# A selective scan on one core: state halves on the partitions, copies by DMA, decay in PSUM

## The edit

A unit now holds 64 channels x 2 halves of the states on the partitions, for two groups of channels (r) side by side, so that delta and u need only be copied and not spread: DMAs copy each 64-row half of them to both partition halves. B and C are stored to DRAM and come back by DMA, broadcast over 64 partitions for all states. VectorE makes du once for eight units, in PSUM. Decay is written to a ring of three PSUM banks in place of six SBUF buffers. The 0/1 matmuls that spread, the splits into high and low, and their masks are gone. Each unit is summed by two matmuls of 64 output rows in place of four of 32 rows for each pair of units.

```diff
-N_DECAY = 6
+N_DECAY = 3
+SUM_LAG = 3
-SPREAD_AHEAD = 4
...
+        scratch = nc.dram_tensor("bc_rows_dram", (B, 2 * NS, L), F32, kind="Internal").ap()
-        decay = sb("decay", [P, N_DECAY, 2, L])
-        dec_ps = [... psum_tensor(f"dec_ps{i}", [P, 2, L], F32) for i in range(2)]
-        drv_ps = [... psum_tensor(f"drv_ps{i}", [P, 2, L], F32) for i in range(2)]
+        du_ps = ... psum_tensor("du_ps", [P, 2, L], F32)
+        decay = [... psum_tensor(f"decay{i}", [P, 2, L], F32) for i in range(N_DECAY)]
...
# SyncE, per batch
+  dup_u:     for half in range(2): for r in range(2):
+                 sp.dma_start(u_d[64 * half:64 * half + 64, b % 2, r::2], u[64 * r:64 * r + 64, b % 3])
+  dup_delta: the same, delta_d <- delta
+  bc:        sp.dma_start(scratch[b], bc_rows[:]).then_inc(bc_stored[b], 16)
+             sp.wait_ge(bc_stored[b], 16)
+             for half in range(2):
+                 sp.dma_start(bc_all[64 * half:64 * half + 64, b % 2], rows[None].broadcast_to([64, 2, NH, L]))
...
# ScalarE
-  act.activation(decay[:, n % N_DECAY, half, 1:L], dec_ps[n % 2][:, half, 1:L], ACT.Exp, scale=a_neg[:, col:col + 1])
+  act.activation(decay[n % N_DECAY][:, r, 1:L], delta_d[:, b % 2, 2 * c + r, 1:L], ACT.Exp,
+                 scale=a_neg[:, 2 * c + r, np:np + 1])
-  "halves": act.activation(delta_h / du_h / du_parts, ..., ACT.Copy)
-  "bc":     act.activation(bc[:, b % 2], bank[:], ACT.Copy)
...
# VectorE
+  du_of(b, c), every 8 units:
+      dve.tensor_tensor(du_ps[:], delta_d[:, b % 2, 2 * c:2 * c + 2], u_d[:, b % 2, 2 * c:2 * c + 2], ALU.mult)
-  dve.tensor_tensor(drive[:, n % N_DRIVE], drv_ps[n % 2][:], bc[:, b % 2, 0:1].broadcast_to([P, 2, L]), ALU.mult)
+  dve.tensor_tensor(drive[:, n % N_DRIVE], du_ps[:], bc_all[:, b % 2, 0, np][:, None].broadcast_to([P, 2, L]), ALU.mult)
   dve.tensor_tensor_scan(state[:, n % N_STATE],
-                         decay[:, n % N_DECAY],
+                         decay[n % N_DECAY][:],
                          drive[:, n % N_DRIVE], 0.0, ALU.mult, ALU.add)
-  bc_parts high and low; "halves": dve.tensor_tensor(delta_h / du_h / du_parts low half, ALU.subtract)
+  dve.tensor_copy(bc_rows[:], bank[0:2 * NS, 0])
...
# TensorE
-  spread(n, delta_h, dec_ps), spread(n, du_h, drv_ps): 2 matmuls of 128x256 each, per unit
-  for quad in range(4): pe.matmul(y_ps[32 * quad:32 * quad + 32, c], gather[:, r], prod[...])      # per 2 units
+  for r in range(2):    pe.matmul(y_ps[64 * r:64 * r + 64, c], gather[:], prod[:, n % N_PROD, r])  # per unit
```

More of the change, by code:

```diff
@@ L22 @@
 C = D_IN // P
[L23 to L27, removed]
+HALF = P // 2
+NH = NS // 2
+UNITS = C * NH
 KB = D_IN // P
@@ L113 @@
 ]
-HOLD = {1: 1, 2: 1, 3: 2, 4: 1}
 ENGINES = {"T": "tensor", "A": "scalar", "V": "vector", "G": "gpsimd", "S": "sync"}
 def order():
-    steps = [((T, A), ("load",)), ((G,), ("masks",)), ((T, A), ("context", 0)), (ALL, ("taps",)), ((A,), ("masks",))]
+    steps = [((T, A), ("load",)), ((G, V), ("masks",)), ((T, A), ("context", 0)), ((T, V), ("taps",)), ((A,), ("masks",))]
     steps += [((T,), ("conv", 0, q)) for q in range(4)]
[L124 to L127, removed]
+    steps += [((T, V), ("project",)), ((A,), ("gate_in", 0)), ((S,), ("dup_u", 0)), ((T, V), ("x_dbl", 0)), ((S,), ("bc", 0)),
+              ((T, A), ("step", 0)), ((T, A), ("context", 1)), *(((T,), ("conv", 1, q)) for q in range(4)),
+              ((A, V), ("softplus", 0)), ((A,), ("tables",)), ((V,), ("delta", 0)), ((S,), ("dup_delta", 0)),
+              ((A, V), ("ahead",))]
     at = {n: [] for n in range(B * UNITS)}
@@ L140, in order @@
     return steps
[L143 to L158, removed]
 def banks(steps):
@@ L168, in banks @@
             continue
-        if kind in ("x_dbl", "bc") and s[1] == 0:
+        if kind == "x_dbl" and s[1] == 0:
             keys, bank = [s], 1
@@ L172, in banks @@
             keys, bank = [s[:2]], WORK if kind == "context" else WORK + 4
-        elif kind in ("context", "x_dbl", "step", "bc") or (kind == "conv" and s[2] == 0):
+        elif kind in ("context", "x_dbl", "step") or (kind == "conv" and s[2] == 0):
             keys, bank = [s[:2] if kind == "conv" else s], 2
         elif kind == "project":
-            keys, bank = [("project", i) for i in range(3)], 0
+            keys, bank = [("project", i) for i in range(2)], 0
         elif kind in ("residual", "normed"):
@@ L268, in gated_block @@
         sp_back = sb("sp_back", [P, C, L])
[L269 to L274, removed]
-        decay = sb("decay", [P, N_DECAY, 2, L])
+        sp_lost = sp_back
+        delta = sp_abs
+        delta_d = sb("delta_d", [P, 2, 2 * C, L])
+        u_d = sb("u_d", [P, 2, 2 * C, L])
         drive = sb("drive", [P, N_DRIVE, 2, L])
@@ L297, in gated_block @@
         h_kept = sb("h_kept", [P, IC, 4, L])
-        dec_ps = [stack.enter_context(nc.psum_tensor(f"dec_ps{i}", [P, 2, L], F32)) for i in range(2)]
-        drv_ps = [stack.enter_context(nc.psum_tensor(f"drv_ps{i}", [P, 2, L], F32)) for i in range(2)]
+        du_ps = stack.enter_context(nc.psum_tensor("du_ps", [P, 2, L], F32))
+        decay = [stack.enter_context(nc.psum_tensor(f"decay{i}", [P, 2, L], F32)) for i in range(N_DECAY)]
         y_ps = stack.enter_context(nc.psum_tensor("y_ps", [P, C, L], F32))
         work = [stack.enter_context(nc.psum_tensor(f"work{i}", [P, 2, L], F32)) for i in range(WORK)]
-        work += drv_ps + dec_ps + [y_ps]
+        work += [du_ps] + decay + [y_ps]
         ctx_loaded = [sem(f"ctx_loaded{b}") for b in range(B)]
@@ L314, in gated_block @@
         project_ready, a_raw, a_ready, gains_ready = sem("project_ready"), sem("a_raw"), sem("a_ready"), sem("gains_ready")
+        u_moved = [sem(f"u_moved{b}") for b in range(B)]
+        delta_moved = [sem(f"delta_moved{b}") for b in range(B)]
+        bc_stored = [sem(f"bc_stored{b}") for b in range(B)]
+        bc_moved = [sem(f"bc_moved{b}") for b in range(B)]
         hi_ready, lo_ready = sem("hi_ready"), sem("lo_ready")
@@ L365, in last_read @@
             }[kind]()
-        def direct(b, which):
-            return which == 0 or b == 0
         def index(b, k):
             return UNITS * b + k
[L378 to L383, removed]
         @block.sync
@@ L407, in _ @@
             for step in steps_of(S):
-                if step[0] == "halves":
-                    b = step[1]
+                b = step[1]
+                if step[0] == "dup_u":
+                    sp.wait_ge(u_ready, b + 1)
                     if b >= 2:
[L411 to L417, removed]
+                        sp.wait_ge(du_ready, C * (b - 1))
+                    for half in range(2):
+                        for r in range(2):
+                            sp.dma_start(u_d[HALF * half:HALF * half + HALF, b % 2].rearrange("p (c r) t -> p r c t", r=2)[:, r],
+                                         u[HALF * r:HALF * r + HALF, b % 3]).then_inc(u_moved[b], 16)
+                elif step[0] == "dup_delta":
+                    sp.wait_ge(delta_ready, b + 1)
+                    if b >= 2:
+                        sp.wait_ge(decay_ready, UNITS * (b - 1))
+                        sp.wait_ge(du_ready, C * (b - 1))
+                    for half in range(2):
+                        for r in range(2):
+                            sp.dma_start(delta_d[HALF * half:HALF * half + HALF, b % 2].rearrange("p (c r) t -> p r c t", r=2)[:, r],
+                                         delta[HALF * r:HALF * r + HALF]).then_inc(delta_moved[b], 16)
+                elif step[0] == "bc":
+                    sp.wait_ge(bc_read, b + 1)
+                    sp.dma_start(scratch[b], bc_rows[:]).then_inc(bc_stored[b], 16)
+                    sp.wait_ge(bc_stored[b], 16)
+                    if b >= 2:
+                        sp.wait_ge(drive_ready, UNITS * (b - 1))
+                        sp.wait_ge(prod_ready, UNITS * (b - 1))
+                    for half in range(2):
+                        rows = scratch[b].rearrange("(w s n) t -> s w n t", w=2, s=2)[half]
+                        sp.dma_start(bc_all[HALF * half:HALF * half + HALF, b % 2],
+                                     rows[None].broadcast_to([HALF, 2, NH, L])).then_inc(bc_moved[b], 16)
@@ L481, in _ @@
                     pool.tensor_tensor(sp_abs[:], sp_pos[:], sp_lost[:], ALU.add).then_inc(sum_ready, 1)
-                elif kind == "delta" and b:
+                elif kind == "delta":
                     pool.wait_ge(ln_ready, b + 1)
                     pool.wait_ge(sum_ready, b + 1)
-                    pool.wait_ge(delta_hi, 2 * b)
-                    pool.wait_ge(delta_lo, 2 * b - 1)
+                    pool.wait_ge(delta_moved[b - 1], 64)
                     pool.tensor_tensor(delta[:], sp_abs[:], sp_ln[:], ALU.add).then_inc(delta_ready, 1)
-                    pool.wait_ge(delta_ready, b + 1)
-                    pool.wait_ge(du_hi, b + 1)
-                    pool.wait_ge(du_lo, b + 1)
```

(154 more changed lines are left out.)

144 lines of the change are left out of this document (46 added, 98 removed).

## What the kernel has to compute

```python
def _ssm_forward(hidden_states, z, ...):       # b=4, 256 channels e, 16 states n, 256 steps l
    x = einsum('ed,bld->bel', in_proj_w, hidden_states)
    u = silu(conv4(x) + conv_b)
    x_dbl = einsum('ke,bel->bkl', x_proj_w, u)              # dt_lo (8 rows), Bm (16), Cm (16)
    delta = softplus(einsum('er,brl->bel', dt_proj_w, dt_lo) + dt_proj_b)
    A = -exp(A_log)                                         # 256 x 16
    def step(state, xs):
        dA = exp(d_t[..., None] * A)
        state = state * dA + (d_t * u_t)[..., None] * B_t[:, None, :]
        y_t = einsum('ben,bn->be', state, C_t)
    ...
    return swapaxes((ys + D * u) * silu(z), 1, 2)

x = x + tanh(g_xattn) * _ssm_forward(ctx, layernorm(x), ...)
h = silu(layernorm(x) @ w_gate) * (layernorm(x) @ w_up)
x = x + tanh(g_ffn) * (keep_2_of_4(h) @ w_down)
```

## Baseline

| | |
|---|---|
| Time, median of 3 runs | 284.71 us (284.11 to 290.09) |
| Span of the profiled execution | 281.2 us |
| TensorE matmul / weight load busy | 211.0 us (75%) / 161.1 us (57%) |
| VectorE busy | 244.9 us (87%) |
| ScalarE busy | 134.9 us (48%) |
| GpSimd busy | 148.4 us (53%) |
| Chain that ended last | VectorE 46%, TensorE 23%, issue 23%, GpSimd 2%, ScalarE 2% |

### Profiler output for the unedited kernel

How to read it: one execution, slowest core, us unless ns; L and a number is a source line. 1 busy time by engine, 2 the same in 40 slices (tenths; PEclk the granted TensorE clock), 3 DMA queues, 4 the chain that set the end, 5 groups by cost and what they waited for, 6 DMA issues and landing times.

```text
span 281.2 us, 3858 instructions
## 1 busy us (share of the span) xinstructions
PE 211.0 (75%) x1311; PEld 161.1 (57%) x1311; DVE 244.9 (87%) x324; ACT 134.9 (48%) x255; POOL 148.4 (53%) x111
## 2 busy tenths in 40 slices
PE   7896678381938667789466999775649998679996
PEld 6574334250724445668235787654427886459994
DVE  0469999999999999999999999999997999773463
ACT  2557988066362473982913527945311356401310
POOL 8103649895866839918453449865361558400000
PEclk9978575555775957999987999899577999999999
DMA  4790000011000000300000002200000010000001
GB/s 122 220 407 29 0 2 0 0 38 37 2 0 0 0 0 2 76 2 1 0 0 0 2 0 68 47 0 2 0 0 0 0 42 1 2 0 0 21 19 37
DMA packets 6981, 8.31 MB, mean 30 GB/s; under 512 B 1898, under 2 KB 5298, under 8 KB 6962
## 3 DMA queue, kind: packets, MB, share of 16 engines
q1 hardware_dynamic: 6962, 8.07, 9.3%
HBM read 5.44 MB, written 1.05 MB: 23 GB/s over the span
## 4 chain that ended last, share of the span: by engine, by line
DVE 46%; PE 23%; issue 23%; POOL 2%; ACT 2%; DMA 1%; DVEq 1%; SPq 0%; POOLq 0%
DVE state L788 18%; DVE drive L688 8%; PE work L1054 6%; DVE beats L849 5%; PE work L1066 3%; PE work L1079 3%; PE dec_ps L1079 2%; DVE delta_h L382 2%; POOL prod L501 2%; DVE h L841 2%; PE work L979 1%; DMA ctx_sb<-in_ctx_dram 1%; PE drv_ps L1079 1%; PE y_ps L928 1%; PE drv_ps L890 1%
## 5 line engine op out<-in xcount | busy, mean ns | idle before, releaser
L501 POOL TENSOR_TENSOR prod<-state,bc 128x512 f32<-128x512 f32 x64 | 103.0, 1620 | 48.7 <-DVE state L788 43.6
L788 DVE TENSOR_TENSOR_SCAN state<-decay,drive 128x512 f32<-128x512 f32 x64 | 103.2, 1612 | 0.0
L534 ACT ACTIVATE decay<-dec_ps,a_neg 128x255 f32<-128x255 f32 x128 | 51.8, 476 | 55.6 <-PE dec_ps L890 55.3
L890 PE MATMUL drv_ps<-du_h,spread_r 128*128 128x256 f32 x128 | 37.9, 385 | 19.8 <-DVE drive L688 18.0
L890 PEld LDWEIGHTS drv_ps<-du_h,spread_r 128*128 128x128 f32 x128 | 25.5, 242 | 35.1 <-DVE drive L688 30.4
L688 DVE TENSOR_TENSOR drive<-drv_ps,bc 128x512 f32<-128x512 f32 x64 | 43.0, 673 | 0.2
L1054 PE MATMUL work<-xnt_lo,up_hi 128*128 128x256 f32 x120 | 36.1, 301 | 4.2 <-DVE xnt_lo L831 1.8
L890 PE MATMUL dec_ps<-delta_h,spread_r 128*128 128x256 f32 x128 | 30.3, 337 | 6.2 <-issue 4.7
L1054 PE MATMUL work<-xnt_hi,up_lo 128*128 128x256 f32 x120 | 34.3, 286 | 0.0
L1054 PE MATMUL work<-xnt_hi,up_hi 128*128 128x256 f32 x120 | 34.3, 286 | 0.0
L928 PE MATMUL y_ps<-prod,gather 128*32 128x256 f32 x256 | 24.9, 471 | 6.3 <-DVE mixed L802 6.3
(11 more groups left out here) (135 smaller groups left out, 353.6 us busy)
## 6 DMA issues: line engine op xcount, KB each, us to landing
du_h<-du_parts SPq DMA_DIRECT2D x12, 128.0 KB, 2.3
x_sb<-in_x_dram SPq DMA_DIRECT2D x4, 256.0 KB, 5.5
up_raw<-in_L_ffn_w_gate_dram SPq DMA_DIRECT2D x1, 1024.0 KB, 7.8
up_raw<-in_L_ffn_w_up_dram SPq DMA_DIRECT2D x1, 1024.0 KB, 9.6
down_sb<-in_L_ffn_w_down_dram SPq DMA_DIRECT2D x1, 1024.0 KB, 11.6
h<-in_L_xattn_conv_w_dram SPq DMA_DIRECT2D x1, 512.0 KB, 3.9
ctx_sb<-in_ctx_dram SPq DMA_DIRECT2D x4, 128.0 KB, 5.1
out_dram<-x_sb SPq DMA_DIRECT2D x2, 256.0 KB, 2.2
```

Source lines behind the costliest of these rows:

```text
L501: pool.tensor_tensor(prod[:, n % N_PROD], state[:, n % N_STATE], bc[:, b % 2, 1:2].broadcast_to([P, 2, L]), ALU.mult).then_inc(prod_ready, 1)
L534: last = act.activation(decay[:, n % N_DECAY, half, 1:L], dec_ps[n % 2][:, half, 1:L], ACT.Exp, scale=a_neg[:, col:col + 1])
L788: dve.tensor_tensor_scan(state[:, n % N_STATE].rearrange("p a t -> p (a t)"), decay[:, n % N_DECAY].rearrange("p a t -> p (a t)"), drive[: ...
L890: last = pe.matmul(dst[n % 2][:, half], spread_r[:, g % ES], src[:, b % 2, quad // 2, c], start=True, stop=True)
```

## Expected

The prediction took VectorE to set the pace, 87% busy from the first scan to the TensorE-bound tail, mostly through scans and drives. Its sum was 284.7 - 26 - 10 + 7 + 6 = 262 us, range 248 to 279.

## Measured

Run time went up by 0.66%.

The kernel with the change takes 286.94 us (median of 20 runs, 285.68 to 288.56); the kernel before, measured again in the same rounds, 285.75 us. The ratio is 1.0066, with a 95% interval of 1.0043 to 1.009: slower by two thirds of a per cent, where 262 us was forecast. The ratio compares fast runs alone, and some of the runs of the kernel before were slow ones, so it lies a little above the ratio of the two medians.

A forecast was written before the change was run, and what follows sets the result against it.

The forecast's parts named there:

- The scan with decay in PSUM stops waiting for GpSimd: VectorE's scans: with decay in PSUM, from 1,612 ns to about 1,200, times 64, 26 us less.
- The other work that goes: VectorE: delta_h, du splits and the B/C split go, eight du products come in; about 10 us net saved.
- I expect the first scan near 33 us: Start: B and C through DRAM behind the weight loads, then broadcast and delta's copies; first scan 7 us later.
- The activation-table windows of ScalarE should now show: about 6 us: ScalarE: seven windows of 6 to 7 us each should show as units get shorter, costing about 6 us.
- the lead of three units: ScalarE's decay: still made only three units ahead while units get shorter, so table windows should show, about 6 us.
- The way to a slower kernel that was named: Scan stays at 1.61 us from PSUM, late start and ScalarE windows outweigh the splits: 295 us; slower given 0.09.
- its other conditions: Slower case, start and ScalarE: a start 10 us later and activation-table windows of 10 us, outweighing the splits saved.

## Review

### Why the prediction was wrong

The forecast was 262 us, made of 26 us from shorter scans, 10 us from other work of VectorE that goes, 7 us lost at the start and 6 us lost to ScalarE's activation-table windows. The kernel took 286.94 us against 285.75 before, because a start 17.9 us later and 22.6 us of new VectorE idle time gave back the 39.2 us of work that VectorE lost.

**The scan with decay in PSUM stops waiting for GpSimd: right, in mechanism and size.** It went from 1,612 to 1,212 ns, 25.6 us over 64 scans. With the three decay buffers put back in SBUF (and, to make room, fewer buffers for drive and u) the scans averaged 1,536 ns and the kernel took 304.84 us, 17.9 more. With buffers of both kinds in one kernel the scans took 1,210 ns from PSUM and 1,548 from SBUF. The Trainium skill's page "SBUF — State Buffer", section "SBUF: two separate sides", describes the port pair that VectorE and GpSimd share as a lock: a VectorE instruction with two SBUF inputs and a GpSimd instruction that reads SBUF take turns, and the later one blocks. By that rule a scan with one operand in PSUM is out of it, and the trace agrees, with 1,212 ns against 1,612.

**The other work that goes: right, a little small.** In the scan phase VectorE was busy 39.2 us less, 25.6 of it the scans, so 13.6 us for the rest where 10 was forecast. That this was on the path held: VectorE was busy for 209.70 of the 213.25 us of the scan phase before. But the chain of waits of the kernel before did not run mostly through scans and drives, as the prediction read it: they are 17.6% and 8.2% of its span, out of VectorE's 46%.

**"I expect the first scan near 33 us": the first step that failed, a term mis-sized by 11 us.** It started at 43.77 us instead of 25.85. The order behind the weight loads was seen, but its lengths were not: from the weights' landing at 22.6 us in the kernel before, the forecast left 10.4 us to the first scan. The 32 KB store of B and C took 11.72 us behind 3 MB of weights and landed at 26.8 us, where the median such store takes 2.3 us. Only then was the broadcast issued, and delta's copies, behind its 2 MB in the same queue, landed at 41.7 us, 14.9 us later; the median such copy takes 2.4 us. With the weight loads issued behind those copies the first scan started at 35.77 us and the kernel took 279.38 us, so the start is paid nearly in full at the end. The page "DMA: Bandwidth & Descriptors" of the Trainium skill, section "Queues, rings and completion order", says that each DMA engine takes the descriptors of a ring in their order; the store's 11.72 us behind the weights agrees.

**"The activation-table windows of ScalarE should now show: about 6 us": the second step that failed.** It was the sum's only term for new waiting of VectorE, and that came to 22.6 us. The windows did show: VectorE idled 2.69 and 3.06 us inside two of them, 5.8 us in all. So that part came near the 6 forecast, though what let the windows show was the depth of the ring and not the lead of three units, which had stayed. The rest of the new waiting the sum put at nothing.

- ScalarE lost its lead. Decay was made three units ahead before and after, and I counted that as equal; but a ring of six let ScalarE write three scans earlier than a ring of three. With six buffers, half in SBUF, VectorE's idle fell from 26.1 to 14.6 us although it was busy for 15.0 us more. Six waits were gone, 12.0 us in all, among them the two inside windows and 2.36 us at a softplus with no table load beside it. With the same buffers, and ScalarE made to wait as for three, five of the six came back, idle rose to 23.3 us and the time from 288.87 to 296.04 us.
- TensorE stood behind its own sums. Each unit is now summed alone with a lag of three, so the sum of unit 8 is reached at slot 11, while VectorE reads the bank at slot 12, as it did for sums in pairs. TensorE waited 11.47 us there in batch 0 and 3.98 us in batch 3; a context's transpose and two gate products came late, and VectorE idled 4.35 and 5.53 us behind them. With that reading two slots earlier, and nothing else changed, these became 3.25 us and nothing, and the kernel took 278.87 us, 8.1 less.

The trace of the kernel before has six such windows in the scan phase, of 3.4 to 5.8 us from the first table load to the end of the second, where the prediction counted seven of 6 to 7. No run has a ring deeper than three with all of decay in PSUM, so what the depth costs there is not shown; 6 to 7 us is its price where half of the scans are the long ones. Whether the 3.25 us left in batch 0 come from what TensorE still waits there, 6.66 us, is not shown either.

**The tail, left out of the sum, grew by 2.0 us.** TensorE ran it at a granted clock of 0.96 instead of 1.00. With the weight loads moved alone it was again 44.1 us at 0.96; with the early reading the clock was 1.00 and the tail 42.6 us, against 42.1 before.

**The way to a slower kernel that was named, a scan that gains nothing from PSUM, did not come.** Its first condition was about the term that was safest; the risk lay in the schedule around it. A start 10 us late was one of its other conditions, and the start came 17.9 us late. With the two schedule edits together, weight loads behind and the early reading, the same change took 270.22 us, 0.9468 of the kernel before (0.9408 to 0.9527). So the placement of decay and copies pays, and the order that was kept from the old kernel hid it. Neither edit was tried on the kernel before, whose VectorE idled only 3.55 us in the scan phase.

### What to carry to other kernels

When a change shortens the units of a pipeline whose other work stands at fixed slots, go through every producer and consumer pair that the change moves by a slot: one reading left at its old slot cost 8.1 us here, about as much as moving 3 MB of loads gave (7.6). A ring's depth is a second distance beside how far ahead work is made: it says which old consumer the producer waits for, and halving it takes the lead away even if the order of issue stays. When an on-chip product is replaced by copies, add up the bytes that stand ahead in the same queue, and issue what is needed first ahead of what is needed later.

### What the runs showed of the hardware

A scan of 512 elements took 1.21 us from PSUM in every case (1,201 to 1,216 ns over 64), whether a GpSimd product ran beside it or not; from SBUF, in the kernel before, it took from 1.21 to 3.29 us.

The broadcast into SBUF was slower than loads. From the page of after, in slices of 7.1 us, the two rows on DMA are:

```profile
DMA  4696970139130034930030671200000100000001
GB/s 120 177 402 162 211 142 0 38 92 209 39 74 0 1 74 89 206 81 2 1 74 0 149 153 36 76 2 1 0 0 0 39 0 0 0 2 0 22 18 38
```

The third slice, which is mostly weight loads in packets of 4 KB, has 402 GB/s; the fifth, which is the broadcast in packets of 8 KB, has 211. The DMA engines were busy for nine tenths or more of both. Delta's copies, in packets of 1 KB, are about half of what the sixth moved, at 142.

TensorE's clock fell after it had stood still. After the 3.98 us wait in batch 3, the 24 matmuls of two gate products took 5.04 us in the chain of after, at a granted clock of 5 tenths in that slice, the 1.2 GHz level, where the kernel before, at 1.00, the 2.4 GHz level, took 2.75 us for 24 of the same shape:

```profile
230.88 5.04 PE work L907 x24
```
